# A graph network kernel: products of a zero block on TensorE, and table products of full shape

## The chip, the cores and the metric

One core of one Trainium2 chip runs the kernel. The metric is the device time of one execution in microseconds; with several executions, their median. The engines are TensorE (PE; its weight loads are PEld), VectorE (DVE), ScalarE (ACT), GpSimd (POOL) and SyncE (SP), which issues most DMAs. TensorE's clock has two levels here, 1.2 and 2.4 GHz; the profile writes the granted one as a share of the higher, 0.50 or 1.00, and as a mean over a stretch.

## The reference

Four graph layers run one after the other over 12500 nodes with 64 features and 212500 edges (200000 random ones in both directions and a loop for each node, sorted by destination). Each layer normalizes its input and adds its result to it:

```
x = x + L0(relu(layernorm(x)))     # 3 times: h = prelu(segsum(w_e * (h @ W)[src], dst) + b); from the 2nd: + h_in; batch norm
x = x + L1(relu(layernorm(x)))     # 3 times: h = relu(segsum(norm_e * (h @ W.T + b)[src], dst)), widths 128, 128, 64
x = x + L2(relu(layernorm(x)))     # (h + segsum((h * norm_l)[src], dst)) * norm_r
x = x + L3(relu(layernorm(x)))     # attention: logits = (h@W1)[dst] - (h@W2)[src] + mlp(edge_attr), softmax by dst,
                                   # sum of a * ((h@W3)[src] + mlp(edge_attr))
```

All of it is float32.

## The kernel before

The 12500 nodes are padded to 98 blocks of 128. Twelve **node stages** (table `STAGES`, numbers 0 to 11) alternate with eight **gather passes** (0 to 7). A pass reads a table in device memory, row by row of each edge's source, into the tile `ring` (`gather`, L653, on GpSimd), and sums 128 edges at a time into a window of `agg` on chip: VectorE builds a one-hot block (L1149), TensorE multiplies the gathered rows by it (`sum_chunk`, L1645), VectorE adds the window (L1163). Passes 1 to 5 do a part of the edges as dense products instead (L1662), and passes 3 to 6 run the edge network beside the sums (`edge_step`, L1728, L1731).

A node stage turns the aggregate into the next table. It runs 14 steps (`STEPS`) of 7 blocks (`SB`), 896 nodes each, two steps to a loop iteration, with two halves h of `zbuf` (the first 1792 columns of `ring`), of `prod` in PSUM and of `stage`:

- stages that start with a layer norm (0, 4, 8, 10): VectorE normalizes 896 rows (`relu_steps`, L1064 and L1065), TensorE transposes 7 blocks (`turn_nodes`, L1585) into `turned`, ScalarE copies them to `zbuf` (`prologue`, L749)
- "affine" stages (1, 2, 3): ScalarE applies the batch norm's scale and bias to 64 rows of `agg`. For stages 1 and 2 it does so twice, into `h_in`, a part of `wide` that the next batch norm adds (L755), and into `zbuf` (L757)
- TensorE multiplies 7 blocks of `zbuf` (as weights, 64 or 128 rows by 128 columns) by the layer's matrix as the moving operand (`multiply`, L1605; the second product of stage 10 is L1607). Rows by moving columns are 64x64 in stages 0, 1 and 2, 64x128 in stage 4, 128x128 in 5, 128x64 in 6, 64x128 and 64x64 in 10. One float32 product is two weight loads and two product records. Residual stages (3, 7, 9, 11) transpose instead (L1603)
- VectorE finishes the rows into `stage` (`finish`, L1085 for stages 0 to 2; up to three operations in others) and SyncE stores them (L487). Stages 4 to 6 transpose the finished table back (`turn_table`, L1619) and ScalarE copies it to `agg` as a start value (L773)
- in stages 0, 1, 2 and 10 GpSimd clears a step's part of `agg` once ScalarE has read it (`clear`, L651)

Between passes 0 to 2 and stages 1 to 3 stands a **batch norm** (`bn_stage`, L1209): ten parts of 1250 nodes, in each two activations on ScalarE (L880, L881, then `relu_done`), on VectorE the PReLU (L1217), the sum with `h_in` for passes 1 and 2 (L1221) and statistics (L1223), and at the end the scale and bias (`bn_done`). TensorE has nothing to do in it.

At the launch SyncE loads x and then 27 small arrays (`small_loads`, semaphore `loaded`). TensorE waits for all of them, for GpSimd's constants (`consts`) and VectorE's set-up (`dve_setup`), multiplies one tiny product that VectorE uses for `centred` (L1026), and begins stage 0. Each engine's queue keeps the written order, and semaphores join them. TensorE's order is written out at the end of its block: node stage, pass, node stage and so on; stage 8, pass 6, stages 9 and 10, pass 7 (attention), stage 11.

## Time and profile before

| | us |
|---|---|
| median of 3 timed runs | 15984.12 (15968.91 to 15988.83) |
| profiled execution, whole time | 15963.3 |
| its span, first to last instruction | 15961.4 |
| TensorE busy | 11958.7 |
| GpSimd busy | 11439.6 |
| VectorE busy | 10483.5 |
| mean granted TensorE clock | 0.862 |

The page gives busy times and shares over the whole span. The stretches in which another engine sets the pace differ, so they are read one by one: a window gives the busy time of each engine in it and how many records that was, and PEclk, the mean granted clock. A row of the timeline merges neighbouring instructions of one kind; "x14" is their number and the second column their joint length, and in brackets stands how long the engine was idle before and what ended that.

### The profile page before, as it was taken

How to read it: one execution, taken by the hardware profiler on the slowest of the kernel's cores; microseconds unless marked ns; L12 is line 12 of the kernel's file. 1: busy time of each engine (PE TensorE's matmuls, PEld its weight loads, DVE VectorE, ACT ScalarE, POOL GpSimd, SP SyncE). 2: the span in 40 equal slices, each digit the busy share in tenths (PEclk: the TensorE clock that was granted, in tenths of full speed). 3: DMA queues.
4: the chain of work that ended last, by engine and by line, in shares of the span. 5: the costliest groups of instructions: out<-in, count | busy, mean ns of one | idle time of the engine just before them, and what ended most of it. 6: DMA issues, size and time to landing. Idle time of an engine off the chain costs nothing.

```text
span 15961.4 us, 281228 instructions
## 1 busy us (share of the span) xinstructions
PE 11958.7 (75%) x54826; PEld 6795.5 (43%) x54826; DVE 10483.5 (66%) x32727; ACT 3017.1 (19%) x4249; POOL 11439.6 (72%) x11204
## 2 busy tenths in 40 slices
PE   5654444457776776888888887776666668999998
PEld 3332333333333333444544453333222226777776
DVE  5655555556665666777667756665555556888888
ACT  0000000010001000333233323332222221222222
POOL 5777777767775776577677767775777774777775
PEclk9999999998877887899899978886555557999999
DMA  7811111146654664677677756663111114566664
GB/s 295 359 18 15 15 15 15 15 112 196 192 170 149 191 199 141 198 234 237 194 232 234 235 169 197 197 197 100 33 33 33 33 33 118 152 152 152 152 153 121
DMA packets 1508305, 2269.61 MB, mean 142 GB/s; under 512 B 728651, under 2 KB 932811, under 8 KB 1488940
## 3 DMA queue, kind: packets, MB, share of 16 engines
q1 hardware_dynamic: 1065744, 1740.76, 33.9%
q0 software_dynamic: 417280, 476.00, 14.6%
q10 hardware_dynamic: 24348, 42.84, 0.8%
q8 instruction: 290, 4.75, 0.1%
q14 instruction: 643, 5.27, 0.1%
HBM read 1926.62 MB, written 331.85 MB: 141 GB/s over the span
## 4 chain that ended last, share of the span: by engine, by line
PE 48%; DVE 16%; issue 13%; DMA 12%; POOL 6%; DVEq 4%; ACT 1%; POOLq 1%; SPq 0%; ACTq 0%
PE psum L1662 11%; PE psum L1645 10%; DMA a_d<-wide 8%; DVE wide L1239 7%; POOL ring L655 6%; PE psum L1832 4%; PE psum L1728 3%; PE psum L1731 3%; DMA ring<-table,idx 3%; PE psum L1858 3%; PE psum L1847 3%; DVE ring L1149 2%; DVE agg L1163 2%; DVEq L1166 2%; PE psum L1605 2%
## 5 line engine op out<-in xcount | busy, mean ns | idle before, releaser
L655 POOL DMA_INDIRECT ring<-table,idx x10592 | 10507.2, 992 | 3836.1 <-issue 2894.2
L1645 PE MATMUL psum<-ring 128*64 128x128 f32 (+1 forms) x17856 | 4371.9, 353 | 3161.4 <-issue 1089.2
L1163 DVE TENSOR_TENSOR agg<-psum,agg 64x128 f32 (+1 forms) x10592 | 3003.1, 284 | 3762.9 <-PE psum L1645 3371.1
L1645 PEld LDWEIGHTS psum<-ring 128*64 128x64 f32 (+1 forms) x17856 | 2492.9, 184 | 5544.2 <-issue 3605.9
L1662 PE MATMUL psum<-xn_flat,stage 128*64 128x512 f32 (+3 forms) x8820 | 3186.9, 646 | 8.9 <-DMA xn_flat<-a_d 5.6
L1149 DVE TENSOR_SCALAR ring<-iota,dst_l,weight 128x128 f32<-128x128 f32 x7264 | 2535.1, 350 | 746.6 <-issue 515.5
L1662 PEld LDWEIGHTS psum<-xn_flat,stage 128*64 128x64 f32 (+1 forms) x8820 | 1182.1, 182 | 962.0 <-issue 866.8
L1239 DVE RECIPROCAL wide<-wide 128x512 f32<-128x512 f32 x416 | 1389.9, 3341 | 0.6
L729 ACT COPY idx<-src_i 128x16 int32 (+1 forms) x558 | 112.8, 202 | 6571.8 <-PE psum L1645 6501.6
L1735 PE MATMUL psum<-hist_hi,stage 128*128 128x98 bf16 x3344 | 804.0, 246 | 351.2 <-DVE hist_hi L1288 331.2
L680 POOL DMA_INDIRECT a_d<-wide x544 | 880.5, 1619 | 171.4 <-issue 167.7
L1288 DVE TENSOR_SCALAR hist_hi<-iota_b,hist_f 128x98 bf16<-128x98 bf16 x3344 | 905.7, 271 | 0.0
L1287 DVE TENSOR_SCALAR stage<-iota_b,hist_f 128x128 bf16<-128x128 bf16 x3344 | 892.9, 267 | 0.3
L1735 PEld LDWEIGHTS psum<-hist_hi,stage 128*128 128x128 bf16 x3344 | 329.6, 101 | 1269.6 <-DVE hist_hi L1288 798.6
L811 ACT ACT_TABLE_LOAD x416 | 533.7, 1283 | 1048.3 <-DVE wide L1241 1044.3
L1731 PE MATMUL psum<-wide,blk 128*128 128x512 f32 x832 | 587.5, 795 | 48.8 <-ACT wide L801 42.2
L1728 PE MATMUL psum<-wide,mlp 6*128 6x512 f32 (+1 forms) x832 | 604.4, 815 | 2.9 <-ACT wide L811 1.3
L1149 DVE TENSOR_SCALAR ring<-iota,dst_l 128x128 f32<-128x128 f32 x1664 | 461.7, 278 | 144.7 <-PE psum L1645 139.0
L805 ACT ACT_TABLE_LOAD x415 | 532.4, 1283 | 9.2 <-issue 0.5
L811 ACT ACTIVATE wide<-wide,mlp_b 128x512 f32<-128x512 f32 x416 | 338.2, 813 | 984.7 <-DVE wide L1241 982.2
L1858 PE MATMUL psum<-wide 128*64 128x128 f32 x3328 | 495.6, 283 | 0.0
L801 ACT ACTIVATE wide<-psum,centred 128x512 f32<-128x512 f32 x416 | 285.8, 687 | 940.8 <-PE psum L1728 935.0
(249 smaller groups left out, 11799.8 us busy)
## 6 DMA issues: line engine op xcount, KB each, us to landing
xn_flat<-a_d SPq DMA_DIRECT2D x1960, 512.0 KB
a_d<-wide SPq DMA_DIRECT2D x9, 25088.0 KB, 175.8
ring<-table,idx POOLq DMA_INDIRECT x10592
wide<-in_dst_rows SPq DMA_DIRECT2D x208, 512.0 KB
stage<-table SPq DMA_DIRECT2D x490, 128.0 KB
wide<-w_table SPq DMA_DIRECT2D x1664, 32.0 KB
wide<-edge_d SPq DMA_DIRECT2D x208, 256.0 KB
wide<-mask_d SPq DMA_DIRECT2D x416, 128.0 KB
```

Of the source, the lines that this page charges most:

```text
L655: pool.indirect_dma_start(gathered[:, k, 0:PASS_WIDTH[q]], None, table, bass.IndirectOffsetOnAxis(ap=idx[:, x, k:k + 1], axis=0))\
L1149: dve.tensor_scalar(onehot[:, k % ONEHOTS, :], iota[:], dst_l[:, bass.ds(col, 1)], scale, ALU.is_equal, ALU.mult).then_inc(onehot_ready, 1)
L1163: dve.tensor_tensor(to, (window3[k % 2] if q == 7 else window[k % 4])[0:w], to, ALU.add).then_inc(added, 1)
L1239: own.step(dve.reciprocal(e_sd, e_sd))
L1287: dve.tensor_scalar(hist_lo[:, k % HIST_RING, :], iota_b[:], hist_f[:, 0, k:k + 1], None, ALU.is_equal)
L1288: dve.tensor_scalar(hist_hi[:, k % HIST_RING, :], iota_b[:, 0:BLOCKS], hist_f[:, 1, k:k + 1], None, ALU.is_equal).then_inc(hist_ready, 1)
L1645: pe.matmul(window[k % 4][0:w], gathered[:, k, 0:w], onehot[:, k % ONEHOTS, :], start=True, stop=True)\
L1662: return pe.matmul(dense(x, w)[:, 0:cols], t_ring(job % SLOTS, w)[:, j, :], a_ring[:, n % SLOTS, j, 0:cols], start=job == 0 and j == 0, st ...
L1728: pe.matmul(e_prod, w, x, start=True, stop=True).then_inc(e_mm, 1)
L1731: pe.matmul(e_var, blk[:], e_sq, start=True, stop=True).then_inc(e_mm, 1)
L1735: pe.matmul(hist, hist_lo[:, k % HIST_RING, :], hist_hi[:, k % HIST_RING, :], start=False, stop=False)\
L1858: last = pe.matmul(to, w1_win[:, h * GROUP + k, :], spread[:, 4 * s + j, :], start=False, stop=k == GROUP - 1, skip_group_check=True)
```

## The change

TensorE gets products of a block of zeros, `warm_in` (128x128, cleared by VectorE), written to 128 otherwise unused PSUM columns: 24 at the very start, after a wait for eight clears; 48 after the loads; eight after each of the ten parts of the three batch norms (`normalizing`); 24 after pass 6 ahead of stage 9; and 24 between stages 9 and 10.

The product of every table stage takes 128 rows of `zbuf` and a matrix of 128 rows and at least 128 columns. The added rows of the 64-row matrices are zero; the added columns are zero or belong to the next layer, their results land in PSUM columns that the next block's product overwrites or nobody reads. The second product of stage 10 is widened in the same way, with `prod_w1` now whole banks.

The affine copy into `h_in` moves from ScalarE to VectorE, one operation ahead of `finish` in stages 1 and 2, with a new semaphore `h_kept` for which GpSimd's clears and the next batch norm wait.

```diff
-        l0_w = sb("l0_w", [D, 3, D])
+        l0_w = sb("l0_w", [P, 4, D])
-        l1_w1 = sb("l1_w1", [D, 128])
+        l1_w1 = sb("l1_w1", [P, 128])
-        l1_w3 = sb("l1_w3", [P, 64])
+        l1_w3 = sb("l1_w3", [P, 128])
-        l3_w = sb("l3_w", [D, 192])
+        l3_w = sb("l3_w", [P, 256])
+        warm_in = sb("warm_in", [P, P])
-        prod_w1 = [psum[:, 4 + h, 0:SB * 64] for h in range(2)]
+        prod_w1 = [psum[:, 4 + h, :] for h in range(2)]
+        spare_ps = psum[:, 7, 384:512]
...
                     pool.wait_ge(z_ready, f * STEPS + i + 1)
+                    if STAGES[f][1] == "affine":
+                        pool.wait_ge(h_kept, (f - 1) * STEPS + i + 1)
                     pool.memset(agg[0:width, i * SC:(i + 1) * SC], 0.0).then_inc(zero_done, 1)
...
                 elif source == "affine":
-                    if f < 3:
-                        act.activation(h_in[:, bass.ds(i * SC, SC)], cols, ACT.Identity, bias=bn[:, 5:6],
-                                       scale=bn[:, 4:5])
                     act.activation(z, cols, ACT.Identity, bias=bn[:, 5:6], scale=bn[:, 4:5]).then_inc(z_ready, 1)
...
+                        if source == "affine" and f < 3:
+                            if at_start(i):
+                                dve.wait_ge(bn_done, f)
+                            dve.tensor_scalar(h_in[:, bass.ds(i * SC, SC)], agg[0:wi, bass.ds(i * SC, SC)], bn[:, 4:5],
+                                              bn[:, 5:6], ALU.mult, ALU.add).then_inc(h_kept, 1)
                         finish(f, i, h)
...
                 if q in DENSE_PASSES:
                     dve.wait_ge(dense_added, TILE0(q + 1))
+                    dve.wait_ge(h_kept, q * STEPS)
...
             link(dve.memset(small[:, 0:1], EPS))
+            for spare in (l0_w[0:D, 3], l3_w[0:D, 192:256], l1_w3[:, 64:128], l0_w[D:P], l1_w1[D:P], l3_w[D:P], zbuf[D:P],
+                          warm_in[:]):
+                dve.memset(spare, 0.0).then_inc(spare_cleared, 1)
             dve.wait_ge(x_loaded, 16)
...
+            def keep_busy(n):
+                for x in range(n):
+                    pe.matmul(spare_ps, warm_in[:], warm_in[:], start=True, stop=True)
+
+            pe.wait_ge(spare_cleared, 8)
+            keep_busy(24)
+            pe.wait_ge(consts, 4)
             pe.wait_ge(loaded, 16 * N_LOADS)
-            pe.wait_ge(consts, 4)
+            keep_busy(48)
             pe.wait_ge(dve_setup, 1)
...
-                    z = zbuf[0:wi, h, b * P:(b + 1) * P]
+                    z = zbuf[0:wi if how.startswith("add") else P, h, b * P:(b + 1) * P]
...
-                    last = pe.matmul(prod[h][:, b * wo:(b + 1) * wo], z, w, start=True, stop=True)
+                    last = pe.matmul(prod[h][:, b * wo:b * wo + w.shape[1]], z, w, start=True, stop=True)
                     if how == "attention":
-                        last = pe.matmul(prod_w1[h][:, b * 64:(b + 1) * 64], z, l3_w[:, 128:192], start=True, stop=True)
+                        last = pe.matmul(prod_w1[h][:, b * 64:b * 64 + 128], z, l3_w[:, 128:256], start=True, stop=True)
...
+            def normalizing(q):
+                pe.wait_ge(added, PASS0(q + 1))
+                for c in range(BN_PARTS):
+                    pe.wait_ge(relu_done, q * BN_PARTS + c + 1)
+                    keep_busy(8)
...
+            normalizing(0)
             node_stage(1)
...
+                normalizing(q)
                 node_stage(q + 1)
...
             edge_pass(6, 8)
+            pe.wait_ge(added, PASS0(7))
+            keep_busy(24)
             node_stage(9)
+            keep_busy(24)
             node_stage(10)
```

## Rows read from the trace of the kernel before

**Rows 1.** Page, part 1: busy us of each engine, share of the span, instructions.
```profile
PE 11958.7 (75%) x54826; PEld 6795.5 (43%) x54826; DVE 10483.5 (66%) x32727; ACT 3017.1 (19%) x4249; POOL 11439.6 (72%) x11204
```

**Rows 2.** Windows in passes 1, 6, 7: length, busy us (records) by engine, PEclk, DMA.
```profile
3500.00:4700.00 1200.00, 926.54 (x4078) 404.04 (x4076) 734.65 (x3515) 12.22 (x60) 909.86 (x953) 0.85 0.63 195
11200.00:13100.00 1900.00, 1243.48 (x3410) 528.82 (x3410) 1105.23 (x3227) 529.96 (x616) 1438.43 (x1516) 0.58 0.16 33
13400.00:15800.00 2400.00, 2400.00 (x17527) 1754.69 (x17528) 2067.93 (x3984) 537.58 (x1198) 1910.85 (x1594) 1.00 0.60 152
```

**Rows 3.** Windows of stages 0, 1, a batch norm, stages 2, 4, 4, 5, 5, 6, 10.
```profile
72.00:142.00 70.00, 67.43 (x295) 57.66 (x295) 25.03 (x43) 12.70 (x15) 11.72 (x14) 1.00 0.22 53
3354.00:3397.00 43.00, 42.07 (x196) 41.88 (x196) 8.45 (x14) 28.53 (x28) 11.72 (x14) 1.00 0.31 70
4820.00:4870.00 50.00, 0.00 (x0) 0.00 (x0) 47.69 (x74) 24.18 (x20) 0.00 (x0) 0.50 0.00 0
4872.00:4915.00 43.00, 42.08 (x196) 41.89 (x196) 8.55 (x14) 28.43 (x28) 11.72 (x14) 0.50 0.31 69
6430.00:6455.00 25.00, 23.44 (x102) 19.78 (x103) 12.76 (x17) 6.31 (x7) 0.00 (x0) 0.50 0.19 56
6460.00:6494.00 34.00, 32.52 (x261) 28.54 (x260) 29.32 (x34) 15.41 (x18) 0.00 (x0) 1.00 0.43 130
7945.00:7950.00 5.00, 3.80 (x18) 3.83 (x19) 0.50 (x2) 2.22 (x3) 0.00 (x0) 0.50 0.00 0
7950.00:7995.00 45.00, 32.54 (x271) 30.20 (x270) 43.93 (x42) 21.64 (x25) 0.00 (x0) 1.00 0.44 133
9465.00:9529.00 64.00, 61.85 (x294) 58.01 (x294) 26.23 (x42) 23.65 (x28) 0.00 (x0) 0.50 0.22 50
13240.00:13347.00 107.00, 106.75 (x482) 97.80 (x479) 35.59 (x49) 11.69 (x13) 11.22 (x14) 0.50 0.31 84
```

**Rows 4.** Line L1605 in stage 0 and 2: ns min/median/max of a record, first and last start.
```profile
L1605 PE MATMUL psum<-l_w,ring x196: 417/417/473, 76.8 to 140.3; 64*128 64x64 f32 x196
...
L1605 PE MATMUL psum<-l_w,ring x196: 417/417/469, 4872.5 to 4914.1; 64*128 64x64 f32 x196
```

**Rows 5.** Timeline (start, length): seven products or transposes in stages 0, 4, 4, 4.
```profile
81.58 3.25 PE L1605 MATMUL psum<-l_w,ring 64*128 64x64 f32 x14
...
6439.75 3.35 PE L1605 MATMUL psum<-l_w,ring 64*128 64x128 f32 x14
...
6468.27 0.93 PE L1585 MATMUL psum<-ident,wide 128*64 128x128 f32 x7
6469.12 1.82 PE L1605 MATMUL psum<-l_w,ring 64*128 64x128 f32 x14
```

**Rows 6.** Costliest groups of stage 2; timeline of two VectorE operations over 1664 columns.
```profile
L757 ACT ACTIVATE ring<-agg,bn 64x896 f32 (+1 forms) x14 | 15.6, 1117 | 0.0
L1085 DVE COPY stage<-psum 128x448 f32<-128x448 f32 x14 | 8.7, 625 | 36.2 <-PE psum L1605 36.2
...
69.26 1.69 DVE L1023 TENSOR_SCALAR agg<-agg 128x1664 f32<-128x1664 f32 x1
...
13366.64 1.03 DVE L1439 TENSOR_SCALAR weight<-weight 128x1664 f32<-128x1664 f32 x1
```

**Rows 7.** Timeline at the launch, in a batch norm, around stage 9.
```profile
18.42 1.87 DVE L1032 BATCH_NORM_STATS2 ring<-xn_flat 128x6 f32<-128x64 f32 x14 [17.55 <-DMA xn_flat<-in_x]
27.60 2.79 SPq L455 DMA_DIRECT2D ends_i<-in_dst_rows  x6
...
70.87 0.14 DVE L1026 TENSOR_TENSOR centred<-mlp_b,psum 128x2 f32<-128x2 f32 x1
...
4856.40 1.32 ACT L881 ACTIVATE ring<-agg,l_minus 64x1250 f32<-64x1250 f32 x1
...
13192.54 1.86 PE L1603 MATMUL psum<-ident,ring 64*128 64x64 f32 x14 [1.49 <-ACT ring L765]
...
13236.66 1.67 PE L1585 MATMUL psum<-ident,wide 128*64 128x128 f32 x7 [8.95 <-DVE wide L1065]
```

More of the change, by code:

```diff
@@ L333, in build @@
         consts = sem("consts")
+        spare_cleared = sem("spare_cleared")
+        warm_done = sem("warm_done")
         pool_own = sem("pool_own")
@@ L349, in build @@
         init_done = sem("init_done")
+        h_kept = sem("h_kept")
         zero_done = sem("zero_done")
@@ L436, in _ @@
             small_loads = [
-                (l0_w[:], a["l0_w"].rearrange("l i o -> i l o")),
+                (l0_w[0:D, 0:3], a["l0_w"].rearrange("l i o -> i l o")),
                 (l0_b[:], a["l0_b"]), (l0_gamma[:], a["l0_gamma"]), (l0_beta[:], a["l0_beta"]),
                 (l0_prelu[:], a["l0_prelu"].partition_broadcast(D)),
-                (l1_w1[:], a["l1_w1"]), (l1_w2[:], a["l1_w2"]), (l1_w3[:], a["l1_w3"]),
+                (l1_w1[0:D], a["l1_w1"]), (l1_w2[:], a["l1_w2"]), (l1_w3[:, 0:64], a["l1_w3"]),
                 (l1_b[:], a["l1_b"].partition_broadcast(P)),
-                (l3_w[:, 0:64], a["l3_w2"]), (l3_w[:, 64:128], a["l3_w3"]), (l3_w[:, 128:192], a["l3_w1"]),
+                (l3_w[0:D, 0:64], a["l3_w2"]), (l3_w[0:D, 64:128], a["l3_w3"]), (l3_w[0:D, 128:192], a["l3_w1"]),
                 (mlp_d[0:3, 0, :], a["wd1"]), (mlp_d[3:6, 0, :], a["wd1"]),
@@ L976, in set_up @@
                 dve.sem_inc(dve_setup, 1)
-                link(dve.tensor_scalar(l3_w[:, 0:64], l3_w[:, 0:64], -1.0, None, ALU.mult))
+                link(dve.tensor_scalar(l3_w[0:D, 0:64], l3_w[0:D, 0:64], -1.0, None, ALU.mult))
                 link(dve.tensor_scalar(l0_minus[:, 0, :], l0_b[:], -1.0, None, ALU.mult))
@@ L1089, in finish @@
                     link(dve.tensor_copy(rows, ps))
-                    dve.tensor_copy(stage[:, h, SB * 128:SB * 192], prod_w1[h]).then_inc(finished, 1)
+                    dve.tensor_copy(stage[:, h, SB * 128:SB * 192], prod_w1[h][:, 0:SB * 64]).then_inc(finished, 1)
                 elif how in ("gcn", "gcn_first"):
@@ L1564, in _ @@
         def _(pe):
-            WEIGHTS = {0: l0_w[:, 0, :], 1: l0_w[:, 1, :], 2: l0_w[:, 2, :], 4: l1_w1[:], 5: l1_w2[:], 6: l1_w3[:],
+            WEIGHTS = {**{n: l0_w[:, n:n + 2, :].rearrange("p l o -> p (l o)") for n in range(3)}, 4: l1_w1[:], 5: l1_w2[:], 6: l1_w3[:],
                        10: l3_w[:, 0:128]}
+            def keep_busy(n):
[4 more added lines that the diff above has]
+            pe.wait_ge(consts, 4)
             pe.wait_ge(loaded, 16 * N_LOADS)
-            pe.wait_ge(consts, 4)
+            keep_busy(48)
             pe.wait_ge(dve_setup, 1)
```

## Prediction

> **What bounds the kernel now.** I read the page's busy times first, then the windows of the long passes, then the windows of the short stages between them, then single product groups. In [rows 1] TensorE is busy 75% of the span and GpSimd 72%, so a share says little. The windows in [rows 2] say more. In a gather pass GpSimd issues 953 gathers in 1200 us, 1.26 us each, and 1516 in 1900 us, 1.25 us each, although TensorE's granted clock is 0.85 of 2.4 GHz in the one and 0.58 in the other. The pace is GpSimd's and does not follow TensorE's clock. In the last pass TensorE is busy all 2400 us at 1.00 already. The change touches no instruction inside a pass. What is left are the short stages between the passes, and there [rows 3] shows TensorE as the bound: busy 67.43 of 70 us in stage 0, 42.08 of 43 in stage 2, 61.85 of 64 in stage 6, 106.75 of 107 in stage 10, at a granted clock of 0.50, that is 1.2 GHz, wherever the record can be believed. It can't be in stages 0 and 1: they are shown at 1.00, but a product record of stage 0 lasts 417 ns, exactly as in stage 2 at 0.50 [rows 4], and stage 1 is busy 42.07 us where stage 2 is busy 42.08 with the same work. I take both as 1.2 GHz.
>
> The two stages that differ are the core of the argument. Stage 5 multiplies 128 rows by 128 columns: its products start in the window at 0.50 that ends at 7950, and the next 45 us are at 1.00 (2.4 GHz) although TensorE is busy only 32.54 of them. Stage 6 multiplies the same 128 rows by 64 columns, is busier, and stays at 0.50 for 64 us [rows 3]. Stage 4 (64 rows, 128 columns) spends 25 us at 0.50 and is then at 1.00. So a busy TensorE did not get its full clock here, and the shape of the products went with it.
>
> A rule of the Trainium skill stands against this reading: its page TensorE: Matmul & The Clock Gate (What's actually happening) says activity releases a default throttle, and its table on why this matters advises keeping TensorE busy without gaps; by that alone stages 2 and 10 would be at full clock already and padding would add nothing, which is the third case below. The trace disagrees: busy 42.08 of 43 us at 0.50.
>
> **The change part by part.** *Padded shapes.* Stages 0, 1, 2, 4, 6 and 10 now multiply 128 rows by 128 columns, in the same number of instructions; stage 10's second product goes from 64 to 128 columns too. At half clock a group of seven products (14 records) takes 3.25 us with 64 columns and 3.35 us with 128 [rows 5], so the wider form costs at most 0.1 us a step even if nothing else happens. I take stage 5 as the nearest row for all six stages: half clock for about the first 4 us of products, full clock after that. At full clock the group takes 1.82 us with 128 columns and seven transposes take 0.93 us [rows 5]. All six stages have 14 steps.
>
> Stage 0: 67.43/14 = 4.82 us a step now; 0.93 + 1.82 = 2.75 at full clock. The gain of 2.07 times 12.5 steps (one and a half at half clock) is 26 us. Next in line is VectorE, busy 25.03/14 = 1.8 us a step, below 2.75.
>
> Stages 1 and 2: 3.0 us a step now. TensorE would need 1.64 to 1.82. Here the next bound is near: ScalarE keeps one activation of 1.117 us a step [rows 6], but VectorE gets the second one (the affine copy into `h_in`) beside its copy of 0.625 us. The moved operation reads 896 columns; an operation of that kind over 1664 columns takes 1.03 us in one place and 1.69 us in another [rows 6], so it costs between 0.55 and 0.91 us and VectorE needs 1.2 to 1.6 us with some waiting between. I take 1.85 us a step, the upper end of TensorE's own, and 12.8 steps: 1.15 times 12.8 is 14.7 us. One activation less before the first product gives 1.1 more. Two stages: 31 us. GpSimd's clearing of `agg` now also waits for VectorE's copy; behind it on GpSimd's queue are only the next pass's gathers, which wait for the last store anyway, and VectorE's copy of a step comes before its own table copy of that step, so this costs nothing.
>
> Stage 4: 102 product records in 25 us at half clock, 261 in 34 us at full clock [rows 3], 4.1 against 7.7 a us. Half clock lasts from 6430 to about 6457; with full rows I let it end near 6440, so that 17 us of work shrink to 9: 8 us.
>
> Stage 6: 61.85/14 = 4.42 us a step, 2.75 at full clock (seven products and seven transposes as in stage 0; VectorE is busy 26.23/14 = 1.9). 1.67 times 12.6 is 21 us.
>
> Stage 10: 107/14 = 7.64 us a step. It has 28 product records instead of 14; at full clock records follow each other at 1.64/14 = 0.117 us (the group without its tail), so 3.28 + 0.93 = 4.2. Gain 3.44 times 13.7: 47 us. VectorE's 35.59/14 = 2.5 us stays below.
>
> *Zero products.* One is two records of 128x128: by stage 5's 18 records in 3.80 us at half clock [rows 3] 2 x 0.211 = 0.42 us, and 0.234 us at full clock. At the launch 24 of them wait for eight clears on VectorE; the clears stand ahead of its work on x, which can't begin before 18.42 us [rows 7], so they are free, and a few us if that wait were gone. The 48 after the loads start once the last load (issued by 30.4 us) has landed, and end by 33 + 48 x 0.42 = 53 us at worst; what they delay, the tiny product for `centred`, is read by VectorE at 70.87 us [rows 7]. Cover 17 us, cost 0. Then TensorE idles past 70.87 us, so I expect stage 0 to begin at half clock regardless.
>
> In the three normalizations eight products follow each part's second activation. They need 3.4 us a part at half clock, 34 us in all, and TensorE is idle for all 50 us of the window in the second one [rows 3]. Its last activation starts at 4856.40 and the first product of stage 2 at 4872.5 [rows 4, 7], so the last eight are over some 10 us before and delay nothing; by the same idle time I credit them with nothing. The first normalization has one operation less in each part and is the tightest; an overrun there would cost at most the last eight, 3 us.
>
> Before stage 9 stand 24 more, and nothing hides these: stage 9's transposes start at 13192.54 after 1.49 us of idle time, in which the pass's last sum is still added [rows 7], and would now follow 24 products: 5.6 us if all at full clock, 10.1 if all at half. I take half clock for eight and full for sixteen, 7.1 us, less some 1.1 us of that idle time: 6 us lost, between 4.5 and 9.0, because stage 9's chain starts with those transposes. The next 24, after stage 9, fall into TensorE's idle 8.95 us ahead of stage 10 [rows 7]: 7.1 us fit, 10.1 would cost 1.2. They should let stage 10 begin at full clock.
>
> Sum: 26 + 31 + 8 + 21 + 47 - 6 = 127 us. On the profiled run (span 15961.4, whole time 15963.3 us) that is 15836. The profiled run lies 21 us below the median of the three timed ones, 15984.1, and the result is compared as a median, so the forecast is 15984 - 127 = 15857 us. Passes behind a stage start earlier by what the stage gives and take as long as before, since GpSimd paces them [rows 2].
>
> **The rivals.** *Some stages stay low.* In stages 0 and 6 transposes with 64 columns take a third of TensorE's time, where stage 5's have 128. If those two do not rise, 47 us are missing: 15904. For it: stage 4's 25 us at 0.50 with such transposes. Against: stage 5 kept 1.00 while idle a quarter of the time.
>
> *The change doesn't do what it says:* zero rows and columns change nothing and the clock stays at 0.50. Then stages 0, 1, 2, 6 and 10 pay 0.1 us x 14 each, 7 us, stage 9 pays 9.0 and stage 10 1.2, and 2 come back from the moved activation: 15984 + 15 = 15999. For it: no row of before shows a product of zeros. Against: stage 5 against stage 6, in which only the columns differ, and the data of the rows are real in most stages.
>
> *Slower: the added columns are paid in full.* If a record of a product with 128 columns took longer than the load of its 128 weight columns hides, each of the 98 products of five stages (0, 1, 2, 6, 10) would grow from 0.43 us by 64 more columns in two records, at 0.211 us for 128, 0.21 us: 21 us a stage, 105 in all, and with the 9 us before stage 9 and no higher clock 16098 us. It decides as soon as the streaming of a record outlasts the weight load. Against it stand the 3.35 us of stage 4 against the 3.25 of stage 0 [rows 5]; for it there is no row.
>
> The Trainium skill's page TensorE: Matmul & The Clock Gate (Back-to-back issue gap) makes the spacing proportional to the moving columns, which is this case: twice the streaming for 128 as for 64. The group rows disagree, as just said.
>
> *More than forecast:* stages 1 and 2 at TensorE's own 1.64 us and full clock from the first step, 20 us more: 15837.
>
> **How the numbers follow.** Forecast 0.72, some stages low 0.14, more than forecast 0.04, no rise 0.08, columns paid 0.02. The predicted time is the forecast's. The range runs from 15822 (the bigger case and 15 us of run spread, the timed runs before lie within 20 us) to 15908 (two stages low): about 0.88 of the chance, a little of which I give back for errors of size. Measurement can tell about 0.2% of this kernel, 32 us, from no change. Faster by more: 0.90. Within: 0.07 (no rise). Slower: 0.03.
>
> **What would show it.** Right: granted clock near 1.00 in stages 1, 2, 6 and 10 after a few us; product groups of 14 records at 1.8 us; stage 10 near 60 us instead of 107; stages 1 and 2 near 27 instead of 43; stage 9 beginning 6 us later after the pass. The passes keep 1.25 us a gather. Wrong: 417 ns product records in those stages; VectorE as releaser of the products in stages 1 and 2 with steps over 2.2 us; a pass that changes by more than 10 us, for which this working has no cause; a normalization whose zero products run into the stage.

## The result and the profile after

The changed kernel takes 15822.9 us (median of 4 runs, 15815.4 to 15827.5); the kernel before, run between them, 15986.5 (15968.9 to 15996.8). The ratio is 0.9897, 95% interval 0.9882 to 0.9912: faster by about 164 us, between 141 and 189. Forecast were 127. Measured against the 15984.1 us on which the forecast was built, 0.9897 is 15819 us, 3 us below the low end of the range (15822) and 38 below the forecast (15857). The 3 us are less than the interval can tell (plus or minus 24 us). The gain is larger than the sum, though, and the rows below show where.

The page of the changed kernel, part 1, against [rows 1]:

```profile
PE 11915.5 (75%) x55546; PEld 6771.6 (43%) x55546; DVE 10508.0 (66%) x32763; ACT 2988.9 (19%) x4221; POOL 11424.3 (72%) x11204
```

720 more records on TensorE (the zero products) and hardly a change in any share: again this line alone says nothing. The windows of the stages do. Same view as [rows 3], for the changed kernel: stages 0, 1, 2, stage 4 in two parts, stages 5, 6 and 10, then a piece of pass 1 and of the last pass as in [rows 2].

```profile
73.00:111.00 38.00, 35.74 (x294) 34.20 (x294) 24.04 (x41) 12.71 (x15) 11.73 (x14) 0.91 0.39 98
3323.00:3346.00 23.00, 23.00 (x191) 22.95 (x192) 16.01 (x26) 14.46 (x14) 10.67 (x13) 0.94 0.52 118
4826.00:4850.00 24.00, 24.00 (x190) 23.90 (x191) 15.94 (x26) 14.42 (x14) 10.65 (x13) 0.90 0.49 112
6371.00:6377.00 6.00, 4.91 (x24) 4.22 (x23) 1.25 (x2) 1.80 (x2) 0.00 (x0) 0.50 0.01 3
6377.00:6425.00 48.00, 42.79 (x366) 39.69 (x363) 42.41 (x50) 22.59 (x26) 0.00 (x0) 1.00 0.42 126
7890.00:7935.00 45.00, 31.87 (x265) 29.56 (x265) 43.69 (x41) 21.12 (x24) 0.00 (x0) 0.98 0.44 133
9390.00:9426.00 36.00, 35.01 (x287) 33.88 (x287) 25.10 (x41) 21.71 (x25) 0.00 (x0) 0.94 0.34 77
13148.00:13205.00 57.00, 55.80 (x488) 55.15 (x485) 37.19 (x52) 12.60 (x14) 11.86 (x14) 0.97 0.54 148
3500.00:4700.00 1200.00, 927.24 (x4094) 414.78 (x4092) 738.46 (x3516) 12.03 (x59) 910.97 (x949) 0.84 0.62 190
13300.00:15700.00 2400.00, 2400.00 (x17533) 1755.16 (x17531) 2069.73 (x3985) 535.72 (x1195) 1886.22 (x1594) 1.00 0.61 153
```

Read the length and the granted clock. The 190-odd records of stages 1 and 2 fit into 23 and 24 us instead of 42, the 294 of stage 0 into 38 instead of 70, stage 6's into 36 instead of 64, stage 10's into 57 instead of 107. Each spends its first few us at 0.50 (stage 10 a part of them) and is at 1.00 for nearly all of its length, where stages 2, 6 and 10 of before were recorded at 0.50. A product record of stage 1 now lasts 275 ns at the median (min/median/max, first and last start), where those of stages 0 and 2 of before lasted 417 [rows 4]:

```profile
L1625 PE MATMUL psum<-l_w,ring x191: 274/275/582, 3322.8 to 3345.9; 128*128 128x128 f32 x191
```

TensorE is still busy nearly throughout: the stages have the same bound, which runs at twice the clock. In the windows of the passes busy times and clock are close to before.

GpSimd gives a cleaner measure of a stage than any window: the time from the last gather of one pass to the first of the next. For stage 1 these are the two gathers (timeline of GpSimd: start, length, idle time before), first in the kernel before, then in the changed one:

```profile
3311.05 0.95 POOL L655 DMA_INDIRECT ring<-table,idx  x1 [0.30 <-DMA a_d<-wide]
...
3400.83 1.04 POOL L655 DMA_INDIRECT ring<-table,idx  x1 [7.08 <-issue]
...
3280.14 0.95 POOL L662 DMA_INDIRECT ring<-table,idx  x1 [0.30 <-DMA a_d<-wide]
...
3350.95 1.04 POOL L662 DMA_INDIRECT ring<-table,idx  x1 [3.48 <-issue]
```

3400.83 - 3311.05 = 89.8 us before, 3350.95 - 3280.14 = 70.8 us now. Read so for all stages, in us, with the gains from the unrounded times; the row of the passes is the span less all the rows above, so it holds stage 11 and the end too:

| | before | changed | gain | forecast |
|---|---|---|---|---|
| first gather of pass 0 (stage 0) | 144.6 | 114.8 | 29.8 | 26 |
| gap of stage 1 | 89.8 | 70.8 | 19.0 | stages 1 and 2: |
| gap of stage 2 | 106.4 | 89.1 | 17.3 | 31 |
| stages 3 and 4 | 166.4 | 157.4 | 9.0 | 8 |
| stage 5 | 62.9 | 62.6 | 0.3 | 0 |
| stage 6 | 71.2 | 48.1 | 23.1 | 21 |
| stages 7 and 8 | 98.7 | 98.3 | 0.3 | 0 |
| stages 9 and 10 | 164.3 | 116.4 | 47.9 | 47 - 6 |
| eight passes together | 15057.1 | 15064.2 | -7.1 | 0 |
| span | 15961.4 | 15821.8 | 139.6 | 127 |

The stages gave 146.7 us. The profiled run of before was a low one (15963.3 against a median of 15986.5 in this comparison), so the medians lie further apart than the two spans; the last section on the prediction comes back to that.

### The profile page after: what moved, and what is told of

The parts are those of the page before. It is cut to its first block, busy times and chain, and to the rows that moved or that the text cites. A ratio compares the mean times of both kernels' runs of the same rounds, so it can differ in the third digit from the quotient of the medians.

```text
span 15821.8 us, 282726 instructions
## 1 busy us (share of the span) xinstructions
PE 11915.5 (75%) x55546; PEld 6771.6 (43%) x55546; DVE 10508.0 (66%) x32763; ACT 2988.9 (19%) x4221; POOL 11424.3 (72%) x11204
## 4 chain that ended last, share of the span: by engine, by line
PE 47%; DVE 16%; issue 13%; DMA 12%; POOL 7%; DVEq 4%; ACT 1%; POOLq 1%; SPq 0%; ACTq 0%
PE psum L1688 12%; PE psum L1671 10%; DMA a_d<-wide 9%; DVE wide L1249 7%; POOL ring L662 7%; PE psum L1863 4%; PE psum L1754 3%; PE psum L1757 3%; PE psum L1889 3%; DMA ring<-table,idx 3%; PE psum L1878 3%; DVE ring L1158 2%; DVE agg L1172 2%; DVEq L1175 2%; PE psum L1927 2%
## 5 line engine op out<-in xcount | busy, mean ns | idle before, releaser
L1757 PE MATMUL psum<-wide,blk 128*128 128x512 f32 x832 | 581.1, 787 | 47.9 <-ACT wide L805 42.2
L1158 DVE TENSOR_SCALAR ring<-iota,dst_l 128x128 f32<-128x128 f32 x1664 | 471.5, 284 | 144.1 <-PE psum L1671 138.1
```

What stands on the lines that cost most here:

```text
L1158: dve.tensor_scalar(onehot[:, k % ONEHOTS, :], iota[:], dst_l[:, bass.ds(col, 1)], scale, ALU.is_equal, ALU.mult).then_inc(onehot_ready, 1)
L1757: pe.matmul(e_var, blk[:], e_sq, start=True, stop=True).then_inc(e_mm, 1)
```

## Experiments

All are edits of the changed kernel unless said otherwise, and all are measured beside runs of the kernel before. The theory: what raised the clock is the shape of the table products, and the zero products outside the stages bring nothing. The rivals: activity ahead of a stage raises the clock (then the zero products are the cause); rows or columns alone are enough; the copy moved to VectorE brings the gain of stages 1 and 2.

**1. No zero products at all.**

```
-            pe.wait_ge(spare_cleared, 8)
-            keep_busy(24)
...
-            keep_busy(48)
+            pe.wait_ge(spare_cleared, 8)
...
-            normalizing(0)
...
-                normalizing(q)
...
-            pe.wait_ge(added, PASS0(7))
-            keep_busy(24)
             node_stage(9)
-            keep_busy(24)
             node_stage(10)
```

> The changed kernel without any zero product; padded shapes and the copy on VectorE stay. My theory: the shape of the table products raises the clock and the zero products bring nothing but 6 us of delay before stage 9. The last normalization gap keeps its 89 us (stage 2) and 71 us (stage 1), stage 0's first product follows at the same time; from the last gather of pass 6 to the first of pass 7 the 116.4 us become about 113 (6 less before stage 9, some 3 more because stage 10 begins at half clock). Whole time about 15820 us, within 5 us of the changed kernel. Rival, activity before a stage raises the clock and the stage only keeps it: the stages run at half clock, gaps as in the kernel before (106 us at stage 2, 164 at stages 9 and 10), whole time near 15980.

15822.8 us, ratio 0.9895 (0.9878 to 0.9911): the whole gain is there without a single zero product. Windows of stage 2 and stage 10:

```profile
4832.00:4854.00 22.00, 22.00 (x179) 21.93 (x179) 15.24 (x24) 13.71 (x13) 9.35 (x12) 0.92 0.51 115
13150.00:13199.00 49.00, 49.00 (x443) 49.00 (x441) 35.01 (x48) 10.78 (x12) 10.14 (x12) 1.00 0.62 169
```

Run 1 still has the copy on VectorE. The gap of stages 9 and 10 is 111.0 instead of 116.4, that of stage 1 is 72.9 instead of 70.8. Where the changed kernel puts 24 zero products between the pass and stage 9, its timeline of TensorE shows

```profile
13097.70 7.36 PE L1583 MATMUL psum<-warm_in 128*128 128x128 f32 x48 [0.57 <-DVE agg L1172]
13104.99 1.08 PE L1623 MATMUL psum<-ident,ring 64*128 64x64 f32 x14
```

7.4 us of zeros in front of the first transposes; without them those start after 1.49 us of idle time, as in the kernel before [rows 7].

**2. Zero products only.** Old shapes and the copy on ScalarE (with it go the copy on VectorE and `h_kept`), every zero product kept. Two of the edits:

```
-                    z = zbuf[0:wi if how.startswith("add") else P, h, b * P:(b + 1) * P]
+                    z = zbuf[0:wi, h, b * P:(b + 1) * P]
...
+                    if f < 3:
+                        act.activation(h_in[:, bass.ds(i * SC, SC)], cols, ACT.Identity, bias=bn[:, 5:6],
+                                       scale=bn[:, 4:5])
```

> All zero products of the changed kernel, with the table products in their old shapes and the copy on ScalarE. My theory: a stage that begins at full clock falls back to half within some 5 us, so each gap stays within 2 us of before's (89.8, 106.4, 166.4, 71.3) and the gap of stages 9 and 10 grows from 164.3 to about 168; whole time 15990, some 4 us over before. Rival, activity ahead keeps the clock up through the stage: stages 1, 2 and 10 lose 15, 15 and 45 us, whole time near 15910.

15983.8 us, ratio 0.9991 (0.9981 to 1.0000). Stages 1, 2 and 6 take 89.7, 107.0 and 71.5 us, as before; the first gather of pass 0 comes at 146.0, stages 9 and 10 take 169.0, 4.7 more. Stages 2 and 10 in windows:

```profile
4880.00:4918.00 38.00, 38.00 (x181) 38.00 (x180) 8.12 (x13) 25.98 (x25) 10.57 (x13) 0.50 0.32 72
13265.00:13365.00 100.00, 99.47 (x448) 91.20 (x448) 35.89 (x49) 10.80 (x12) 10.14 (x12) 0.50 0.33 90
```

Runs 1 and 2 settle the first rival between them: padded shapes and the moved copy without zero products give the whole gain of the stages, zero products with the old shapes and the old copy give them nothing.

**3 and 4. Only the rows, only the columns.** In run 3 the weights keep their old columns (`l0_w[:, n, :]`, `l1_w3[:, 0:64]`, second product of stage 10 `l3_w[:, 128:192]`) and all 128 rows; in run 4 the columns are 128 and the rows as before (in the second product of stage 10, `l3_w[0:wi, 128:256]`, too):

```
-                w = WEIGHTS.get(f)
+                w = WEIGHTS[f][0:wi] if f in WEIGHTS else None
...
-                    z = zbuf[0:wi if how.startswith("add") else P, h, b * P:(b + 1) * P]
+                    z = zbuf[0:wi, h, b * P:(b + 1) * P]
```

> The changed kernel with the old number of columns: all products of stages 0, 1, 2 and 10 have 128 rows but 64 columns (stage 10's first product 128), stage 6 is as before, stage 4 is 128 by 128. If columns decide: stages 0, 1, 2 and 6 stay at half clock (gaps 89, 105, 71 us), only stage 4 gains its 9 us and stage 10 perhaps part; whole time about 15980. If rows decide: stages 0, 1, 2 and 10 gain as in the changed kernel and only stage 6's 23 us are missing: about 15847.

> The changed kernel with 64 rows where the data have 64: stages 0, 1, 2, 4 and 10 multiply 64 rows by 128 columns, stage 6 is 128 by 128. If columns alone decide: all gains stay but stage 4's, gaps 71, 89, 166, 48, 116 us, whole time about 15833. If both are needed: stage 4's pattern, half clock for 25 us of products and then full, comes back in stages 0, 1, 2 and 10; stages 1 and 2 then gain at most a few us each (gaps 86 and 103), stage 6 keeps its 48 us; whole time about 15890.

Both fell outside what I had written. Rows only: 15906.8 us, 0.9947 (0.9931 to 0.9964). Columns only: 15955.4 us, 0.9977 (0.9967 to 0.9987). The gaps:

| us | before | rows only | columns only | both (changed) |
|---|---|---|---|---|
| first gather of pass 0 | 144.6 | 141.4 | 147.0 | 114.8 |
| stage 1 | 89.8 | 88.8 | 88.9 | 70.8 |
| stage 2 | 106.4 | 105.7 | 105.9 | 89.1 |
| stages 3 and 4 | 166.4 | 157.1 | 161.8 | 157.4 |
| stage 6 | 71.2 | 71.6 | 48.0 | 48.1 |
| stages 9 and 10 | 164.3 | 116.7 | 170.1 | 116.4 |

Stages 0, 1 and 2 rose only with both: with 128 rows by 64 columns they stayed at 0.50, with 64 rows by 128 columns as well. Stage 6, which has 128 rows of data, rose with the columns. Stage 10 rose with the rows alone; its first product has 128 columns anyway, and that its second has 64 did no harm. Rows only, windows of stages 0, 2, 6 and 10:

```profile
80.00:135.00 55.00, 55.00 (x266) 52.38 (x265) 21.01 (x35) 10.97 (x14) 10.88 (x13) 0.50 0.22 50
...
4865.00:4907.00 42.00, 41.13 (x193) 41.14 (x194) 16.94 (x27) 15.54 (x15) 11.51 (x14) 0.50 0.30 68
9440.00:9495.00 55.00, 55.00 (x266) 52.35 (x266) 23.90 (x40) 20.60 (x24) 0.00 (x0) 0.50 0.24 55
13225.00:13272.00 47.00, 47.00 (x430) 47.00 (x429) 34.15 (x47) 10.35 (x12) 10.14 (x12) 1.00 0.65 176
```

Columns only, stages 0, 2, 6 and 10:

```profile
80.00:140.00 60.00, 60.00 (x259) 50.46 (x258) 20.56 (x34) 10.90 (x13) 10.06 (x12) 0.50 0.20 46
...
4880.00:4918.00 38.00, 38.00 (x180) 38.00 (x180) 16.32 (x26) 13.51 (x13) 10.90 (x13) 0.50 0.34 77
...
9468.00:9500.00 32.00, 30.24 (x265) 29.00 (x263) 24.28 (x40) 20.26 (x24) 0.00 (x0) 1.00 0.39 88
13230.00:13330.00 100.00, 100.00 (x446) 90.46 (x446) 35.37 (x48) 10.79 (x12) 10.14 (x12) 0.50 0.31 83
```

In both fences TensorE is busy nearly from end to end, at 0.50 in the one row and 1.00 in the next: the busy time that the profile shows does not tell them apart, the shape does. (The ends of products in a profile are modelled, so a busy TensorE is not one that works at its peak.) Run 4 also prices wider columns at half clock: the first gather of pass 0 comes 1.0 us later than in run 2, which has the same zero products (147.0 against 146.0), nothing shows in stages 1 and 2, and the last gap is 1.1 us longer (170.1 against 169.0).

Rows have a price of their own in stage 0, where transposes of a block with 128 rows alternate with the table products. Two starts of the transposes in run 2 (products of 64 rows), then in run 3 (128 rows), all at half clock:

```profile
105.34 1.70 PE L1600 MATMUL psum<-ident,wide 128*64 128x128 f32 x7
...
110.15 1.70 PE L1600 MATMUL psum<-ident,wide 128*64 128x128 f32 x7
...
103.69 1.70 PE L1605 MATMUL psum<-ident,wide 128*64 128x128 f32 x7
...
108.06 1.70 PE L1605 MATMUL psum<-ident,wide 128*64 128x128 f32 x7
```

A step takes 4.81 us with 64 rows and 4.37 with 128, and the first gather comes 4.6 us earlier (141.4 against 146.0) without any rise of the clock. So not all of stage 0's gain need be the clock's; how much of the price is left at full clock no run shows. Run 12 meets the same price.

**5. The copy back on ScalarE.**

```
                 elif source == "affine":
+                    if f < 3:
+                        act.activation(h_in[:, bass.ds(i * SC, SC)], cols, ACT.Identity, bias=bn[:, 5:6],
+                                       scale=bn[:, 4:5])
...
-                            dve.tensor_scalar(h_in[:, bass.ds(i * SC, SC)], agg[0:wi, bass.ds(i * SC, SC)], bn[:, 4:5],
-                                              bn[:, 5:6], ALU.mult, ALU.add).then_inc(h_kept, 1)
```

The waits for `h_kept` go too.

> The changed kernel with the affine copy back on ScalarE. In my sum stages 1 and 2 need the move: with two activations of 1.12 us a step ScalarE sets 2.25 us a step and more, against the 1.62 that the changed kernel shows. So each of the two gaps grows by 0.63 us x 14, 8.8 us, and 1.1 for the earlier start: 70.8 becomes about 80.5, 89.1 about 99; whole time about 15842 us, other gaps as in the changed kernel. Rival, the activations overlap at full clock or are shorter in a row, and the shapes alone bring the gain: gaps stay at 71 and 89, 15823.

15836.1 us, ratio 0.9908 (0.9892 to 0.9925); gaps of stages 1 and 2: 78.7 and 96.1. Costliest groups in a piece of stage 1 (busy us, mean ns, idle time before and who ended it):

```profile
L1620 PE MATMUL psum<-l_w,ring 128*128 128x128 f32 x145 | 19.2, 282 | 3.2 <-ACT ring L762 3.2
...
L762 ACT ACTIVATE ring<-agg,bn 64x896 f32 x10 | 11.2, 1120 | 0.0
L760 ACT ACTIVATE wide<-agg,bn x9 | 10.2, 1128 | 0.3
```

ScalarE runs without idle time and TensorE waits for it. So in stages 1 and 2 the shapes alone give 11.1 and 10.3 us, and the moved copy 7.9 and 7.0 more. The copy is worth that only once the clock is up: in runs 3 and 4, where it sits on VectorE at half clock, it brought, together with the wider rows or columns there, 0.5 to 1.0.

**6. No zero products before stage 9.** The others stay.

```
-            pe.wait_ge(added, PASS0(7))
-            keep_busy(24)
             node_stage(9)
```

> The changed kernel without the 24 zero products ahead of stage 9; the 24 ahead of stage 10 and all others stay. The run without any showed the gap of stages 9 and 10 at 111.0 us, 5.3 less than with both. If the second 24 help stage 10 begin at full clock, the gap here is about 109 to 110 (2 less than 111.0); if they do nothing, 111. Stage 1's gap stays at 70.8. Whole time about 15817, not to be told from the changed kernel's by the total.

15807.6 us, ratio 0.9892 (0.9876 to 0.9909). The gap is 110.6: these 24 cost 5.8 us. The 24 before stage 10 bring 0.4 against run 1, and run 7, which has the same products here, shows 108.9: between 0.4 and 2.1 us, about what gaps of the same code differ by.

**7. Zero products up to the start of stages 0, 1 and 2.** On top of run 6:

```
+            keep_busy(100)
             pe.wait_ge(dve_setup, 3)
...
                     keep_busy(8)
+                if q < 2:
+                    keep_busy((24, 36)[q])
```

> As the last one, and zero products right up to the first product of three stages: 100 after the tiny setup product (stage 0), 24 and 36 more after the last part of the first two normalizations (stages 1 and 2), to close the idle 26, 7 and 12 us. If the clock kept its level through less idle time, the half-clock start of each stage goes: about 2.5 us less at stage 0 and 2 us less each at stages 1 and 2 (gaps 69 and 87), whole time about 15811. Rival, the last zero products run at half clock and reach into the stages: gaps 3 us and more over 71 and 89.

15819.0 us, ratio 0.9898 (0.9881 to 0.9914). First products of stages 2, 1 and first transposes of stage 0 in the timeline, with the idle time before them:

```profile
4821.14 19.09 PE L1626 MATMUL psum<-l_w,ring 128*128 128x128 f32 x141 [3.57 <-ACT ring L761]
...
3322.07 8.19 PE L1626 MATMUL psum<-l_w,ring 128*128 128x128 f32 x70 [1.79 <-ACT ring L761]
...
73.08 1.67 PE L1606 MATMUL psum<-ident,wide 128*64 128x128 f32 x7 [4.08 <-DVE wide L1069]
```

Stage 1 now begins at 1.00 and its gap is 69.4. Stages 0 and 2 begin at 0.50; the first gather of pass 0 comes at 113.8, and stage 2's gap is 90.5, so its added products brought nothing. Stage 10, whose code is that of run 6, here begins at full clock, its first transposes after 0.99 us of idle time (timeline, then the window from there):

```profile
13148.97 0.93 PE L1606 MATMUL psum<-ident,wide 128*64 128x128 f32 x7 [0.99 <-DVE wide L1069]
...
13149.00:13154.00 5.00, 3.91 (x35) 3.67 (x36) 2.16 (x4) 1.80 (x2) 1.70 (x2) 1.00 0.01 3
```

**8. Old shapes, with wide zero products mixed in.** Run 1 with the shapes and rows of the kernel before, and in `multiply`:

```
+                    if f in (0, 1, 2, 6, 10) and b in ((0, 2, 4, 5) if f == 10 else (2, 5)):
+                        pe.matmul(flat[:, 1024 * h + SC:1024 * (h + 1)], warm_in[:], warm_in[:], start=True, stop=True)
```

> Old shapes of all table products and no zero products outside the stages, but zero products of 128 by 128 put among the real ones: two a step in stages 0, 1, 2 and 6, four a step in stage 10. Copy on VectorE. If wide products among narrow ones raise the clock (as the run with 128 rows and the old columns did in stage 10): stages 1 and 2 at about 2.1 us a step, gaps near 79 and 95, stage 6 near 57, stages 9 and 10 near 131, whole time near 15905. Rival, each product must itself be wide, or these are too few: the added ones are paid at half clock, 0.84 us a step (1.7 in stage 10), gaps near 101, 118, 83 and 188, whole time near 16055.

16069.6 us, ratio 1.0057 (1.0041 to 1.0074), slower. Neither theory holds for all stages. Stages 2 and 6 in windows:

```profile
4940.00:4990.00 50.00, 50.00 (x188) 42.81 (x188) 13.03 (x21) 10.49 (x11) 9.21 (x11) 0.50 0.22 50
9545.00:9575.00 30.00, 30.00 (x278) 30.00 (x276) 20.83 (x34) 18.41 (x21) 0.00 (x0) 1.00 0.34 77
```

Stage 6, whose own products have 128 rows and 64 columns, rose with two wide ones a step among them: 54.5 instead of 71.2 us. Stages 0, 1, 2 and 10, with 64 rows, stayed at half clock with such additions (in stages 0 and 1, where the record of the clock is not to be trusted, by product records of 417 to 418 ns at the median): the first gather came at 171.5, the gaps were 114.3, 131.3 and 214.3. And the additions cost far more than I had written: against the 88.9 us of stage 1 with the copy on VectorE (run 4) 25.4 us for 28 products, 0.91 us each.

**9 and 10. Both kernels once more, unchanged.**

> The kernel before, unchanged, profiled once more. Open is why the medians differ by some 165 us when the stages of the two traces differ by 148. First theory, the profiled run on which the sum was built was a quick one in its passes: the eight passes here (first to last gather) add up to 15070 to 15085 us instead of 15057, each gap within 1 us of the first trace. Second theory, the passes are the same and a gap was longer in the typical run. Third, the passes of the changed kernel are quicker by themselves: then the sum here is again near 15057 and the time near 15963.

> The changed kernel, unchanged, profiled once more beside the kernel before: ratio near 0.9895 with a narrower interval. Run spread in the passes: their sum between 15045 and 15075 us (15064 in the first trace), gaps within 1 us of the first trace (70.8, 89.1, 157.4, 62.6, 48.1, 98.3, 116.4). If the gather passes between stages 4 and 6 are what varies, they differ from 1450 and 1442 us by up to 10 us here, and the other passes by under 4.

The kernel before: 15972.1 us (the runs of before beside it 15972.5), profiled run 15972.4. Its passes add up to 15069.6 instead of 15057.1, its gaps agree within 0.6 us with one exception: stages 3 and 4 took 161.7 instead of 166.4. The changed kernel: 15814.3 us, ratio 0.9903 (0.9888 to 0.9918), passes 15051.8 instead of 15064.2, gaps within 1.3 us. Single passes moved by as much as 20 us between two executions of the same kernel: pass 5 of before took 1472.5 and 1492.8, pass 4 1456.6 and 1450.0. Over all traces here the sum of the passes lies between 15045 and 15074 us and shows no order by kernel: 15057, 15070, 15074 for before twice and run 2, 15064, 15052, 15059 for the changed one twice and run 1. The 20 us of pass 5 can be found on GpSimd: the same 1120 gathers waited for TensorE's sums for 123.0 us of idle time in the first trace and for 144.1 in this one.

```profile
L655 POOL DMA_INDIRECT ring<-table,idx x1120 | 1060.9, 947 | 482.8 <-issue 279.1 <-PE psum L1645 123.0 <-ACT idx L729 80.7
...
L655 POOL DMA_INDIRECT ring<-table,idx x1120 | 1060.2, 947 | 504.1 <-issue 278.2 <-PE psum L1645 144.1 <-ACT idx L729 81.7
```

So the sum of the stages, not the span, is the measure of what the edits did to the stages; and of the 9.0 us of stages 3 and 4, 4.7 were the first trace's own.

**11. The version that the runs point to.** Without the zero products before stages 9 and 10, and with more before stages 0, 1 and 2:

```
+            keep_busy(108)
             pe.wait_ge(dve_setup, 3)
...
+                if q < 2:
+                    keep_busy((24, 48)[q])
...
-            pe.wait_ge(added, PASS0(7))
-            keep_busy(24)
             node_stage(9)
-            keep_busy(24)
             node_stage(10)
```

> The changed kernel without zero products ahead of stages 9 and 10, and with 108 more behind the tiny setup product, 24 more after the first normalization and 48 more after the second. The run before showed stage 1 beginning at full clock after 1.8 us of idle time (gap 69.4) and stages 0 and 2 falling back after 4.1 and 3.6 us. If the idle time decides, stages 0 and 2 now begin at full clock too: first gather of pass 0 near 112 (114.8 in the changed kernel), gaps 69.4 and 86, gap of stages 9 and 10 at 111; stages 12 us less than the changed kernel together, whole time about 15808. Rival, the added products slip to half clock and run into the stages: gap of stage 2 over 91.

15797.0 us (15789.1 to 15807.0), ratio 0.9888 (0.9873 to 0.9903), the lowest median of all but not told apart from the 0.9903 of the changed kernel in the same session. Windows around the first products of stages 0, 1 and 2:

```profile
75.00:80.00 5.00, 3.96 (x20) 3.47 (x19) 1.25 (x2) 1.80 (x2) 1.67 (x2) 0.50 0.03 12
3320.00:3325.00 5.00, 3.27 (x30) 3.08 (x28) 4.08 (x10) 1.42 (x3) 0.00 (x0) 1.00 0.02 5
...
4820.00:4825.00 5.00, 4.10 (x37) 3.91 (x36) 2.32 (x6) 2.46 (x3) 0.84 (x1) 1.00 0.00 0
```

Stages 1 and 2 now keep 1.00, after 1.8 and 0.9 us of idle time. Gaps: 69.4 and 87.7; the changed kernel's are 71.0 and 87.8 in the same session, so stage 2 won 0.1 us by it. Stage 0 fell back (2.3 us idle before its first transposes, 1.0 between the first and second group) and won nothing. By stages this version is 5.8 us below the changed kernel: 751.2 against 757.0, of which the 24 before stage 9 are nearly all; the 12 us that were expected did not come.

**12. The mixed run with fitting rows.** As run 8, but the added products take `warm_in[0:wi]`:

> As the run with old shapes and zero products among the real ones, but the added ones have as many rows as the stage's own (64 in stages 0, 1, 2 and 10; 128 in stage 6). There an added product cost 0.87 us in stages 1 and 2 where two records of 0.21 us were expected. If the change between 64 and 128 rows costs the rest, an added product costs 0.42 to 0.5 us here: gaps of stages 1 and 2 near 102 and 118, stages 9 and 10 near 192, first gather of pass 0 near 158. Rival, it is the added product as such: gaps stay at 114, 131 and 214. Stage 6 at 54.5 in both cases. None of stages 0, 1, 2 and 10 rises over 0.50.

16005.5 us, ratio 1.0020 (1.0011 to 1.0030), slower by 33 us; first gather at 157.8, gaps 100.8, 117.7, 55.8 and 187.0: all near what was written. An added product now costs (100.8 - 88.9) / 28 = 0.43 us. Timelines of TensorE in stage 2, first run 8, then this one:

```profile
4951.94 0.79 PE L1627 MATMUL psum<-warm_in 128*128 128x128 f32 x2
4952.67 1.97 PE L1623 MATMUL psum<-l_w,ring 64*128 64x64 f32 x8
```

```profile
4922.04 0.74 PE L1627 MATMUL psum<-warm_in 64*128 64x128 f32 x2
4922.57 1.38 PE L1623 MATMUL psum<-l_w,ring 64*128 64x64 f32 x6
```

Start to start the two records take 0.73 us with 128 rows among 64, 0.53 with 64 rows. The eight narrow records behind them start 1.89 us before the next addition in run 8 (4954.56) and six of them 1.17 us before it here (4923.74), 0.24 us a record against 0.20. The change between the two row counts has a price of its own, 0.48 us per added product by the gaps; runs 2 and 3 had shown 0.44 us a step for it in stage 0. Rows as such have none: stage 1 with 128 rows throughout took 88.8 us, with 64 rows 88.9 (runs 3 and 4).

## Why the prediction was right or wrong

**The bound** (short stages, TensorE at 1.2 GHz; passes paced by GpSimd): right for the stages, where all the gain that the traces can place lies. For the passes it was too simple: in pass 5 GpSimd's gathers wait for TensorE's sums for over 120 us, and that wait varies from run to run. So the sign of being wrong that the prediction names, a pass that changes by more than 10 us, did come (pass 4 went from 1456.6 to 1441.9 us), but the unchanged kernel's pass 5 moves by 20 us by itself: the sign was set too tight.

**The shape raises the clock**: right in its result for all six stages. What I did not separate is rows and columns; I wrote of stage 5 against stage 6 that only the columns differ, which is true of those two, and runs 3 and 4 show that the 64-row stages did not rise without the rows. Stage 4 had its full clock for most of its length before as well and shows no more than an earlier rise. The rivals "the change doesn't do what it says" (no rise) and "some stages stay low" (0 and 6) did not happen. "Slower" is refuted directly by run 4, which runs 128 columns at half clock in stages 1 and 2 for nothing. In runs 2 to 4 stages that were busy 38.00 of 38 and 55.00 of 55 us by the profile stayed at 0.50. The Trainium skill's page TensorE: Matmul & The Clock Gate (What's actually happening) says that activity releases the throttle; if the profile's busy time is taken for the activity, these rows disagree with it.

**What failed is the size of a step at full clock.** The mechanism held, but this length stands in every large term of the sum, and it was too long each time: 2.75 us in stages 0 and 6, 1.85 in stages 1 and 2, 4.2 in stage 10. The runs showed 2.4 and 2.5, 1.6, and 3.8 in their place. I took the length of a timeline group as its time: 1.82 us for seven products, 0.93 for seven transposes, together 2.75. A group's length runs to the end of its last record, and by then the next group has started. [rows 5] had shown it: the transposes of stage 4 start at 6468.27, its products at 6469.12, 0.85 us later and not 0.93. Stage 0 of the changed kernel:

```profile
83.32 1.73 PE L1625 MATMUL psum<-l_w,ring 128*128 128x128 f32 x14
84.89 0.93 PE L1605 MATMUL psum<-ident,wide 128*64 128x128 f32 x7
85.65 1.73 PE L1625 MATMUL psum<-l_w,ring 128*128 128x128 f32 x14
```

From start to start the products take 1.57 us and the transposes 0.76, 2.33 a step. The Trainium skill says on its page TensorE: Matmul & The Clock Gate (Step-by-step: what each phase is for) that the drain of one product overlaps the fill of the next. The starts here agree: 84.89 lies before the end of the group of 83.32, at 85.05. Term by term:
- Stage 0: 29.8 us instead of 26, steps near 2.4 instead of 2.75. The term gave all of it to the clock; by runs 2 and 3 some of it may be the price of changing rows that the padding saves.
- Stages 1 and 2: 36.3 instead of 31. I took 1.85 us a step, against the 1.64 of TensorE's own rows, for fear of VectorE; it was 1.6. GpSimd's clears, which follow each step's copy, came 1.53 and 1.58 us apart near the end of stage 1, and the copy and the table copy took 0.73 + 0.62 = 1.35: VectorE fits below TensorE's 1.6, which is what the case "more than forecast" had said for these stages.
- Stage 6: 23.1 instead of 21, steps of 2.5 instead of 2.75, the same cause.
- Stage 10: 146 records of one of its two lines in 40 us, 3.84 us a step instead of 4.2; stages 9 and 10 together gave 47.9 instead of 41.
- Stages 3 and 4: 9.0 measured, 8 forecast, but 4.7 of it belonged to the first trace (run 9); against the second trace of before the gain is 4.3, so this term was too large.

**Zero products**: 6 us lost before stage 9, measured 5.8 (run 6); those at the launch and in the normalizations are hidden as argued, and by run 1 worth at most the 2 us of stage 1, where I gave nothing. That the last 24 "should let stage 10 begin at full clock" was half true: they are hidden, and the mean clock around the stage's start was 0.92 and then 0.74,

```profile
13145.00:13150.00 5.00, 2.33 (x19) 1.85 (x18) 4.34 (x7) 1.18 (x2) 0.49 (x1) 0.92 0.00 0
13150.00:13155.00 5.00, 5.00 (x35) 4.86 (x34) 0.00 (x0) 0.90 (x1) 1.21 (x2) 0.74 0.01 3
```

while in run 7 the stage kept 1.00. Without them the gap is 111.0 and 112.0 (runs 1 and 11), with them 110.6 and 108.9 (runs 6 and 7). My fear of an overrun in the first normalization was unfounded: TensorE idles 7.15 us before stage 1.

**From the sum to the time.** With the stages' measured 146.7 in place of 127 the forecast would have been 15837, inside the range, and the medians still give 164 (141 to 189) here and 158 in the second comparison (131 to 179 by its interval). So 10 to 17 us more stand between the medians than between the stages. I had allowed for the spread of the runs only at the end of the bigger case, and sized that case itself with the same long steps.

One pair of traces can't tell 17 us from the spread of the passes, and the medians of before came out at 15984, 15986, 15995, 15978 and 15972 in five sessions. Yet the remainder comes back with the same sign in versions whose stages gained little or lost. Run 2's stages take 905.7 us in all, those of before 904.3 and 901.0 in its two traces, but its median is 11 us below that of before beside it. Run 12's stages take 945.7, 41 to 45 us more, and its median is only 33 above. Run 4's take 882.8, 18 to 22 less, and its median is 40 below. That leaves 8 to 21 us that these three share with the changed kernel. They have neither the risen clock (but for stage 6 in runs 4 and 12) nor all the zero products (run 12 has none outside its stages) nor always the moved copy (run 2 has it on ScalarE) in common. All of them have the larger tiles and the eight clears at the launch; no run undid these, and the sums of the passes in the fourteen traces overlap. So some 147 of the 164 us are shown to be the stages', and the cause of the rest stays open.

## What to carry to other kernels

Where small products set the pace and the granted clock stays at half, compare the shapes of the stages that rise with those that don't before adding work to keep the engine busy: here zero rows and columns in operands that were there anyway, with one copy moved out of their way, gave the 147 us of the stages, and separate zero products gave at most 2 us a stage and cost 6 where they stood on the path. Take a step's time from start to start of the same group, never as a sum of group lengths. When an engine doubles its speed, look for the next one in line: the copy moved off ScalarE was worth about 1 us a stage or less before the clock rose and 7 to 8 after. And measure a remainder against versions that should not have it, before calling it spread.

## What the runs showed of the hardware that I had not expected

- With 64 rows, TensorE busy 100 of 100 us with 128 columns in both products of stage 10 stayed at 0.50 (run 4); with 128 rows and 64 columns stages 0, 1, 2 and 6 stayed there too (run 3); yet stage 6 with 128 rows, 64 columns and two wide zero products a step rose (run 8), and stages with 64 rows and such additions didn't.
- Stage 4 rises late in the kernel before although its products have 64 rows: between them stand transposes of a 128 by 128 block, which stage 10, with the same product shape, doesn't have. That these are the reason was not tried.
- A product of 128 rows between products of 64 rows costs 0.91 us at half clock, one of 64 rows 0.43 (runs 8 and 12). Stage 0 at half clock takes 4.81 us a step with 64-row products between its transposes of 128 rows and 4.37 with 128-row ones (runs 2 and 3).
- The clock was still at 1.00 after 1.8 and 0.9 us of idle time (stages 1 and 2, run 11) and at 0.50 after 3.6 and 7.2 (stage 2 in run 7, stage 1 in the changed kernel). The idle time alone does not sort them: stage 10 kept 1.00 after 0.99 us in run 7 and lost it for a while in the changed kernel, with 1.58 and 1.09 us before its first two groups of transposes.
- The mean granted clock of the page's core is 0.77 for the changed kernel and 0.86 for the one before, which is slower. The record of before shows 1.00 from the launch to its first change, through stages 0 and 1, although their product records last 417 ns as at 0.50 [rows 4]. The length of a record tells the clock where the record of the clock does not.
